# 16-bit replicated ids, quad-major features and a new step order in a fused recommendation tower

**Profile.** The page is one execution under the profiler, slowest core; times in us unless marked ns, Lnnn a source line. Parts: engine busy times, 40 slices in busy tenths (PEclk is TensorE's granted clock), DMA queues, the critical chain, the costliest instruction groups (busy, mean ns, idle before and its releaser), DMA issues.

```text
span 429.3 us, 8292 instructions
## 1 busy us (share of the span) xinstructions
PE 375.5 (87%) x2993; PEld 359.3 (84%) x2993; DVE 235.2 (55%) x247; ACT 187.4 (44%) x347; POOL 282.6 (66%) x308
## 2 busy tenths in 40 slices
PE   3567789941999999999999999999999999999756
PEld 3566789941989998999899999999899989999656
DVE  6477638930148913793359624981489137932201
ACT  7465253630424652366236633565246533662211
POOL 6777777777777777777777777777777777300020
PEclk9888899995999999999999999999999999999969
DMA  8995223334214367332524473449533963200220
GB/s 221 255 225 135 66 77 115 87 76 144 58 49 120 80 82 143 110 91 76 145 70 118 90 110 87 124 90 84 122 122 90 92 117 110 71 7 2 60 43 1
DMA packets 35630, 42.54 MB, mean 99 GB/s; under 512 B 19668, under 2 KB 28557, under 8 KB 35616
## 3 DMA queue, kind: packets, MB, share of 16 engines
q1 hardware_dynamic: 25699, 23.17, 27.3%
q0 software_dynamic: 9376, 19.04, 16.3%
q10 hardware_dynamic: 540, 0.15, 0.2%
HBM read 36.57 MB, written 5.76 MB: 99 GB/s over the span
## 4 chain that ended last, share of the span: by engine, by line
PE 73%; POOL 7%; DMA 6%; issue 5%; DVE 3%; SPq 3%; ACT 2%; ACTq 1%; DVEq 0%; POOLq 0%
PE ps_g L419 22%; PE ps_s L388 14%; PE ps_s L390 13%; PE ps_m L431 9%; POOL gathered L355 7%; PE ps_t L400 6%; PE ps_m L439 6%; DMA gathered<-tbl_dram,ids_now 5%; DVE one_hot L656 2%; SPq L259 2%; ACT feats L546 2%; PE ps_m L447 1%; DMA z_last<-z 1%; PE ps_s L481 1%; ACTq L259 1%
## 5 line engine op out<-in xcount | busy, mean ns | idle before, releaser
L355 POOL DMA_INDIRECT gathered<-tbl_dram,ids_now x288 | 278.0, 965 | 89.4 <-issue 83.2
L656 DVE TENSOR_TENSOR one_hot<-ids_rep,ps_r 125x1280 fp32r<-125x1280 int32 (+1 forms) x144 | 178.8, 1300 | 12.3 <-PE ps_s L390 10.8
L388 PE MATMUL ps_s<-one_hot,table_hi 125*128 125x256 f32 x624 | 163.4, 298 | 9.0 <-DVE table_lo L718 3.2
L390 PE MATMUL ps_s<-one_hot,table_lo 125*128 125x256 f32 x624 | 156.6, 287 | 0.0
L388 PEld LDWEIGHTS ps_s<-one_hot,table_hi 125*128 125x128 f32 x624 | 122.2, 196 | 11.9 <-issue 6.3
L390 PEld LDWEIGHTS ps_s<-one_hot,table_lo 125*128 125x128 f32 x624 | 122.4, 196 | 0.0
L541 DVE COPY z<-ps_g 108x416 f32<-108x416 f32 x64 | 37.8, 590 | 137.9 <-PE ps_g L419 137.5
L419 PE MATMUL ps_g<-feats 128*108 128x104 f32 x1024 | 104.5, 259 | 6.4 <-ACT feats L546 6.4
L419 PEld LDWEIGHTS ps_g<-feats 128*108 128x108 f32 x1024 | 101.4, 175 | 9.5 <-ACT feats L546 8.0
L546 ACT ACTIVATE feats<-ps_t 128x512 f32<-128x512 f32 (+1 forms) x80 | 92.4, 1156 | 24.8 <-PE ps_t L400 24.8
L546 ACT ACTIVATE feats<-ps_s 128x256 f32<-128x256 f32 x72 | 50.1, 695 | 84.2 <-PE ps_s L390 79.6
(11 more groups left out here) (44 smaller groups left out, 83.2 us busy)
## 6 DMA issues: line engine op xcount, KB each, us to landing
ids_rep<-ids_selected_dram SPq DMA_DIRECT2D x21, 384.0 KB, 11.9
z_dram<-z SPq DMA_DIRECT2D x28, 175.5 KB
gathered<-tbl_dram,ids_now POOLq DMA_INDIRECT x288, 2.5
table_raw<-tbl_dram SPq DMA_DIRECT2D x6, 448.0 KB
table_raw<-tbl_dram SPq DMA_DIRECT2D x3, 560.0 KB
packed<-z_dram SPq DMA_DIRECT2D x56, 29.2 KB
packed<-z_dram SPq DMA_DIRECT2D x28, 26.0 KB
z_last<-z SPq DMA_DIRECT2D x6, 87.8 KB
```

What stands on the lines that cost most here:

```text
L355: pool.indirect_dma_start(gathered[:, j, s, :], None, tables[GATHERED[s]], bass.IndirectOffsetOnAxis(ids_now[:, j, s:s + 1], 0),).then_inc ...
L388: pe.matmul(ps_s[:, i % 2, 0:CHUNK], table_hi[:, rows, :], picks, start=(first + b == 0), stop=False)
L390: mm = pe.matmul(ps_s[:, i % 2, 0:CHUNK], table_lo[:, rows, :], picks, start=False, stop=(first + b == BLOCKS[i] - 1))
L656: dve.tensor_tensor(one_hot[:, at % SET_RING, 0:n * CHUNK].rearrange("p (b s) -> p b s", b=n), ids_rep[0:RP, i, :].unsqueeze(1).broadcast_ ...
```

**Timings so far.**

| | before |
|---|---|
| median of 3 runs | 431.31 us (430.59 to 433.22) |
| profiled execution: its own time | 431.18 us |
| profiled execution: span | 429.3 us |
| PE busy | 375.5 us (87%) |
| DVE busy | 235.2 us (55%) |
| ACT busy | 187.4 us (44%) |
| POOL busy | 282.6 us (66%) |
| mean granted TensorE clock | 0.96 |
| ids_rep DMAs (384 KB each), x21: median from issue to landing | 11.9 us |
| gathers, x288: median from issue to landing | 2.5 us |

**Reference program.**

```python
e = jnp.stack([tbl_0[ids[:, 0]], ..., tbl_26[ids[:, 26]]], axis=1)   # 2048 x 27 x 128
xactions = jnp.einsum('bfd,bgd->bfg', e, e)
z = xactions[:, _TRIL_I, _TRIL_J]          # np.tril_indices(27, k=-1): 351 pairs
h = jnp.concatenate([z, dense_ctx], axis=1)   # 2048 x 367
h = jnp.maximum(h @ W_top1 + b_top1, 0.0)     # 512
h = jnp.maximum(h @ W_top2 + b_top2, 0.0)     # 256
y = h @ W_top3                                # 1
```

**Patch.**

- The ids of the selected tables are loaded once as 32-bit numbers, narrowed to 16 bits by VectorE, stored to DRAM (`ids16`), and replicated from there: 192 KB for each DMA of three tables in place of 384 KB. These DMAs are issued by ScalarE, each behind the copy of its third selected table, in place of by SyncE at the start of its turn.
- `feats` is laid out [quad, feature, sample] in place of [sample, feature], a product is 104 x 104 in place of 108 x 104, and the pairs are packed by other spans (25 rows of 13, and a rest of 26 in three reads in place of one of 13).
- The steps are reordered: turn1 4 stands before products 5 to 7 and, in the last chunk, behind them and layer3; in the first chunk the transposes come one select later.
- In the last chunk the stores and loads of tile 0 are shared between SyncE and GpSimd, and the layers' outputs go to `h1` and `h2`, since `ids_rep` is now too small for them.

```diff
 NQ_TILE = TILE // QUAD
-MS = QUAD * NF
 NG1 = NF - 1
+MS = QUAD * NG1
...
-KPARTS = [(0, 9), (9, 18), (18, 26)]
+KPARTS = [(0, 9), (9, 18), (18, 25)]
 KC = len(KPARTS)
 DENSE_ROWS = [(0, 11), (11, 16), (16, 16)]
 REST = KC - 1
-KROWS = [SPAN * (r1 - r0) + d1 - d0 + SPAN * (c == REST)
+N_REST = SPAN + 12 + 1
+KROWS = [SPAN * (r1 - r0) + d1 - d0 + N_REST * (c == REST)
          for c, ((r0, r1), (d0, d1)) in enumerate(zip(KPARTS, DENSE_ROWS))]
-READS = [QUAD + (d1 > d0) + (c == REST) for c, (d0, d1) in enumerate(DENSE_ROWS)]
+READS = [QUAD + (d1 > d0) + 3 * (c == REST) for c, (d0, d1) in enumerate(DENSE_ROWS)]
...
-STEPS_0 = [("select", 0), ("turn0", 0), ("select", 1), ("turn0", 1), ("select", 2), ("turn0", 2), ("select", 3),
-           ("turn0", 3), ("select", 4), ("turn0", 4), ("select", 5), ("turn1", 0), ("select", 6), ("turn1", 1),
-           ("select", 7), ("select", 8), ("turn1", 2)] + PRODUCTS[0:4] + [("turn1", 3)] + PRODUCTS[4:8] + [
+STEPS_0 = [("select", 0), ("select", 1), ("turn0", 0), ("select", 2), ("turn0", 1), ("select", 3), ("turn0", 2),
+           ("select", 4), ("turn0", 3), ("select", 5), ("turn0", 4), ("select", 6), ("turn1", 0), ("select", 7),
+           ("turn1", 1), ("select", 8), ("turn1", 2)] + PRODUCTS[0:4] + [("turn1", 3)] + PRODUCTS[4:8] + [
            ("turn1", 4)] + PRODUCTS[8:]
 
-STEPS = [("select", 0), ("select", 1), ("turn0", 0), ("select", 2), ("turn0", 1), ("select", 3), ("turn0", 2),
-         ("select", 4), ("turn0", 3), ("select", 5), ("turn0", 4), ("select", 6), ("turn1", 0), ("select", 7),
-         ("turn1", 1), ("select", 8), ("turn1", 2), ("layer1", 0), ("turn1", 3)] + PRODUCTS[0:2] + [
-         ("layer1", 1)] + PRODUCTS[2:5] + [("layer2", 0)] + PRODUCTS[5:8] + [("turn1", 4)] + PRODUCTS[8:12] + [
-         ("layer3", 0)] + PRODUCTS[12:]
-
-STEPS_LAST = STEPS + [("last1", 0), ("last2", 0), ("last3", 0), ("last1", 1), ("last2", 1), ("last3", 1)]
+SELECTS = [("select", 0), ("select", 1), ("turn0", 0), ("select", 2), ("turn0", 1), ("select", 3), ("turn0", 2),
+           ("select", 4), ("turn0", 3), ("select", 5), ("turn0", 4), ("select", 6), ("turn1", 0), ("select", 7),
+           ("turn1", 1), ("select", 8), ("turn1", 2), ("layer1", 0), ("turn1", 3)] + PRODUCTS[0:2] + [
+           ("layer1", 1)] + PRODUCTS[2:5] + [("layer2", 0)]
+
+STEPS = SELECTS + [("turn1", 4)] + PRODUCTS[5:12] + [("layer3", 0)] + PRODUCTS[12:]
+
+STEPS_LAST = SELECTS + PRODUCTS[5:8] + [("layer3", 0), ("turn1", 4)] + PRODUCTS[8:] + [
+              ("last1", 0), ("last2", 0), ("last3", 0), ("last1", 1), ("last2", 1), ("last3", 1)]
...
+    rest = [SPAN + e for e in range(SPAN)] + [NG1 * f + NG1 - 1 for f in range(1, 13)] + [NG1 * NG1 - 1]
+    return [NF * r + e for r in range(r0, r1) for e in range(SPAN)] + rest * (c == REST)
...
+LAST_BY_POOL = [[0, 4, 2], [0, 0, 4]]
+
+ONE_HOT_AFTER = [3, 8, 13]
...
-        ids_rep = sb("ids_rep", [P, N_SELECTED, CHUNK], I32)
+        ids_rep = sb("ids_rep", [P, N_SELECTED, CHUNK], I16)
+        ids_wide = sb("ids_wide", [N_SELECTED * CHUNKS, CHUNK], I32)
+        ids_narrow = sb("ids_narrow", [N_SELECTED * CHUNKS, CHUNK], I16)
...
-        feats = sb("feats", [P, CHUNK, NF])
+        feats = sb("feats", [P, NQ, NF, QUAD])
...
-        h_last = ids_rep[:].bitcast(F32)
+
+        ids16 = nc.dram_tensor("ids16", (N_SELECTED, BATCH), I16, kind="Internal").ap()
...
         def store_z(eng, to, of, s, done):
 
-            eng.dma_start(to[s].rearrange("(f g) u -> f g u", g=NG1), of[s * NF:(s + 1) * NF, s]).then_inc(done, 16)
+            eng.dma_start(to[s].rearrange("(f g) u -> f g u", g=NG1), of[s:MS:QUAD, s]).then_inc(done, 16)
...
         def load_rest(eng, to, cols, of, done):
 
-            eng.dma_start(to[KROWS[REST] - SPAN:KROWS[REST], REST, cols],
-                          of[:, SPAN:2 * SPAN, :].rearrange("s a u -> a s u")).then_inc(done, 16)
+            at = KROWS[REST] - N_REST
+            eng.dma_start(to[at:at + SPAN, REST, cols], of[:, SPAN:2 * SPAN, :].rearrange("s a u -> a s u")
+                          ).then_inc(done, 16)
+            last_column = of[:, NG1:SPAN * NG1, :].rearrange("s (f g) u -> f g s u", g=NG1)[:, NG1 - 1]
+            eng.dma_start(to[at + SPAN:at + N_REST - 1, REST, cols], last_column).then_inc(done, 16)
+            eng.dma_start(to[at + N_REST - 1:at + N_REST, REST, cols],
+                          of[:, NG1 * NG1 - 1:NG1 * NG1, :].rearrange("s a u -> a s u")).then_inc(done, 16)
...
-            def load_ids_rep(k):
-                for q in range(N_SELECTED // IDS_PIECE):
-                    i = q * IDS_PIECE
-                    sp.wait_ge(one_hot_made, NS * (k - 1) + sets_through(i + IDS_PIECE - 1))
-                    src = ids_selected[i:i + IDS_PIECE, bass.ds(k * CHUNK, CHUNK)]
-                    sp.dma_start(ids_rep[:, i:i + IDS_PIECE, :], src.partition_broadcast(P)
-                                 ).then_inc(ids_rep_loaded[q], 16)
...
                 sp.wait_ge(z_stored, 16 * QUAD * (k + 1))
+                load_rest(sp, packed, slice(0, CHUNK), z_dram, packed_ready)
                 for c in range(KC):
                     for s in range(QUAD):
                         load_spans(sp, packed, 0, z_dram, c, s, packed_ready)
-                load_rest(sp, packed, slice(0, CHUNK), z_dram, packed_ready)
...
-            load_ids_rep(1)
             pack(0)
             with sp.Fori(1, CHUNKS - 1) as k:
-                load_ids_rep(k + 1)
                 pack(k)
...
+                store_z(sp, z_last[j], z_half[j], 0, z_last_stored[j])
+                store_z(sp, z_last[j], z_half[j], 1, z_last_stored[j])
+                sp.wait_ge(z_last_stored[j], 16 * (2 + j))
+                sp.wait_ge(z_last_by_pool[j], 16 * (2 - j))
+                load_rest(sp, packed_last, cols, z_last[j], last_ready[j][REST])
+                for s in range(QUAD):
+                    load_spans(sp, packed_last, j * TILE, z_last[j], 0, s, last_ready[j][0])
                 if j == 0:
-                    for s in range(QUAD):
-                        store_z(sp, z_last[j], z_half[j], s, z_last_stored[j])
-                    sp.wait_ge(z_last_stored[j], 16 * QUAD)
-                    for c in range(KC):
-                        for s in range(QUAD):
-                            load_spans(sp, packed_last, j * TILE, z_last[j], c, s, last_ready[j][c])
-                else:
-                    store_z(sp, z_last[j], z_half[j], 0, z_last_stored[j])
-                    store_z(sp, z_last[j], z_half[j], 1, z_last_stored[j])
-                    sp.wait_ge(z_last_stored[j], 16 * 3)
-                    sp.wait_ge(z_last_by_pool, 16)
-                    for s in range(QUAD):
-                        load_spans(sp, packed_last, j * TILE, z_last[j], 0, s, last_ready[j][0])
-                load_rest(sp, packed_last, cols, z_last[j], last_ready[j][REST])
...
-            pool.wait_ge(z_by_act, BANKS // 2 * CHUNKS)
-            pool.wait_ge(z_by_dve, BANKS // 2 * CHUNKS)
-            store_z(pool, z_last[1], z_half[1], 3, z_last_by_pool)
-            pool.wait_ge(z_last_stored[1], 16 * 3)
-            pool.wait_ge(z_last_by_pool, 16)
-            for s in range(QUAD):
-                load_spans(pool, packed_last, TILE, z_last[1], REST, s, last_by_pool)
+            for j in range(TILES):
+                pool.wait_ge(z_by_act, BANKS // 2 * (CHUNKS - 1) + BANKS_TILE // 2 * (j + 1))
+                pool.wait_ge(z_by_dve, BANKS // 2 * (CHUNKS - 1) + BANKS_TILE // 2 * (j + 1))
+                if j == 0:
+                    store_z(pool, z_last[j], z_half[j], 2, z_last_by_pool[j])
+                store_z(pool, z_last[j], z_half[j], 3, z_last_by_pool[j])
+                pool.wait_ge(z_last_stored[j], 16 * (2 + j))
+                pool.wait_ge(z_last_by_pool[j], 16 * (2 - j))
+                if j == 0:
+                    for s in range(QUAD):
+                        load_spans(pool, packed_last, j * TILE, z_last[j], 1, s, last_by_pool[j][1])
+                for s in range(2 if j == 0 else 0, QUAD):
+                    load_spans(pool, packed_last, j * TILE, z_last[j], REST, s, last_by_pool[j][REST])
...
                 for u in range(BANK_QUADS):
-                    s0 = (n * BANK_QUADS + u) * QUAD
-                    four = feats[:, s0:s0 + QUAD, :]
+                    four = feats[:, n * BANK_QUADS + u, :, :].rearrange("p f s -> p (f s)")
                     out = ps_g[0:MS, n % G_RING, u * QUAD * NG1:(u + 1) * QUAD * NG1]
-                    mm = pe.matmul(out, four.rearrange("p s f -> p (s f)"), four[:, :, 1:NF], start=True, stop=True)
+                    mm = pe.matmul(out, four[:, 0:MS], four[:, QUAD:QUAD + MS], start=True, stop=True)
...
-                                       h_last[:, c, j * TILE:(j + 1) * TILE], start=(c == 0), stop=(c == N1 - 1))
+                                       h1[:, c, j * TILE:(j + 1) * TILE], start=(c == 0), stop=(c == N1 - 1))
...
```

(81 more changed lines are left out.)

**Forecast.** It took TensorE to bound the kernel from about 106 us on, with GpSimd's gathers close below and pacing it after the change. Its sum was 431.3 - 12.5 - 4 (tail) = about 415 us, range 407 to 424 us.

**Effect.** Faster: a run takes 3.2% less time than it did.

The changed kernel takes 417.38 us (median of 4 runs, 415.78 to 419.09) against 430.95 us before (429.78 to 433.22). The ratio is 0.968, with a 95% interval of 0.9623 to 0.9736. The profiled execution has a span of 415.6 us against 429.3, 13.7 us less, at the same mean clock (0.96).

The account below looks back on a forecast made before the run.

Parts of the forecast that it names:

- limit (the gathers' pace): After the change, GpSimd's 36 gathers per chunk, about 1.25 us apart, would pace TensorE at 45.0 us per chunk.
- first term: Chunk 1, TensorE idle 13.96 us until 105.62 us behind three 384 KB replications: 9 to 12 us would come back.
- pace of TensorE: Later chunks: hidden 0.76 us feats wait and 0.4 us from narrower products bring 45.7 us to about 44.5 per chunk.
- start of the last chunk: turn1 3, at 384.4 us before, would start 11 to 14 us earlier, once its gathers land near 370 to 373 us.
- tail: After the last chunk's gathers: tile 0's twelve loads on two queues win 2 to 4 us, reordering about 1 us more.
- the 3% of the prediction: Product matmuls: 104 in place of 108 weight columns may take some 3% off 2.27 us for 24 matmuls.
- The 16-bit operand changes nothing: One-hots: their 16-bit operand was expected to change nothing that the prediction could price.
- the issues on ScalarE should be absorbed by shorter feats copies: ScalarE: DMA issues, under 1 us each, would be absorbed by shorter feats copies with runs of four.
- The way to slower: Selects: ScalarE's issues and slower comparisons cost 2 us in seven chunks, stall stays: about 437 us; slower by over 1%: 0.04.

**Why the prediction was right in its time, and which steps missed.**

The prediction was 415 us, 407 to 424; 417.38 us were measured. Its direction, its limit (the gathers' pace) and its first term held. Its pace of TensorE and the start of the last chunk were mis-sized on the cautious side, and its tail missed on the other side. That these misses nearly cancel is luck.

**The main cause of the outcome.** TensorE had fallen behind the gathers, and the change brings it up to them, where it stops. It does so in two ways: the stall of chunk 1 is mostly gone (the first products of chunk 1 start at 100.52 us in place of 110.83), and TensorE's own work per chunk fell from 45.7 to 43.7 us. With the ids part alone (16-bit, spread, issued by ScalarE) the kernel took 422.63 us against 430.93, with everything but the ids part 418.51 us, with both 417.38 us. That the gathers' pace is now the limit is shown by leaving out two of a chunk's 36 gathers, which take 45.0 us to issue: the changed kernel then took 409.94 us and ran at 43.7 us per chunk, while the kernel before, with the same gathers left out, stayed at 430.33 us.

**Why the two parts do not add.** Alone they win 8.3 and 12.4 us, together 13.6. By the traces of these kernels (which add up to 8.5, 10.6 and 13.7 us), 2.5 us of the difference are lost up to chunk 1, which the ids part alone reaches 8.2 us earlier, the rest alone 4.6 us and both 10.3 us, and 2.8 us in the tail, where the changed kernel met the lower clock for longer. From chunk 1 to the last the rest wins 5.2 us alone and 5.1 us with the ids part: it would win 12 us (six times 2.0), and alone it loses half of that to gathers that land late behind 384 KB replications, with the ids part to GpSimd's pace. So a kernel that kept a stall of 10.20 us in chunk 1 came within 1.1 us of the changed one, and its 418.51 us lie in the predicted range as well: the total alone does not bear out the prediction's main term, the stall; the stretches do.

**"Three replications of 384 KB keep the gathers in the DMA engines; 9 to 12 us of the 14 us stall come back."** Right: chunk 1 is reached 10.3 us earlier. In the kernel before, the three were issued from 86.85 to 89.8 us and took 8.0 to 15.7 us to land; the last, issued at 89.4, took 15.7 and landed near 105 us, and TensorE's transposes started at 105.62. The gathers for these transposes have no landing in that trace, but they have one in the trace of the kernel before with two gathers fewer per chunk, with a stall of 13.84 us at the same place: 11.5 to 14.9 us after their issue, in place of the usual 2.5. With the bytes halved and the burst kept the stall was 4.76 us (424.68 us in all), with the bytes kept and the burst spread no wait for gathers at that place was over 3.3 us (425.63 us). The Trainium skill, DMA: Bandwidth & Descriptors, section Queues, rings and completion order, says that a DMA's semaphore increment is a strongly ordered write that lands only behind all earlier writes of the same DMA engine, across its queues.
**"TensorE would need about 44.5 us per chunk."** Too high; it is 43.7 us, 2.0 us less than before and not 1.2. By the chains, from the start of layer 1 to the end of the products 23.4 us became 22.0, and from there through the selects 22.3 us became 21.7. Of the first 1.4 us, 0.7 us is the product matmuls (12.5 us per chunk became 11.8; 24 of them took 2.27 us and take 2.20, which is the 3% of the prediction and 0.4 us for 128, and the last groups of a chunk gave another 0.3), and 0.7 us is the wait for `feats` behind turn1 4. The 0.6 us in the selects was not in the sum. The chain before has a one-hot between a chunk's last products and the next selects:

```profile
173.72 3.14 PE ps_g L419 x32
...
177.40 1.49 DVE one_hot L656
```

This piece is gone after the change, where the third one-hot set is made after product 13 and not after 15. That link was read from the chains only, and neither it nor the layout, the 104 columns or the order of the steps was tried by itself.

**"So the gathers at 45.0 us would pace it, and turn1 3 of the last chunk starts 11 to 14 us earlier."** The mechanism is right, and this is the step that kept the total right although the pace was mis-sized: whatever TensorE gains beyond the gathers' pace is lost again. The figure of 45.0 us does not follow from the starts that the prediction gave for it, 4.2 to 368.8 us for 288 gathers: these average 1.27 us, 45.7 us per chunk, since GpSimd waits for staged ids early in the run (6.2 us in all). Later gathers do start 1.25 us apart (in the kernel before at 77.33 and, five gathers on, at 83.58 us). The size of the gain was low: 15.4 us, by the first transposes of turn1 3, after and before:

```profile
368.82 0.60 PE L410 MATMUL ps_t<-ident,gathered 128*128 128x128 f32 x4
```

```profile
384.24 0.60 PE L400 MATMUL ps_t<-ident,gathered 128*128 128x128 f32 x4
```

**"In the tail, 2 to 4 us from the shared queues and about 1 us from the order."** This term missed. From the first products of the last chunk to the end the kernel before took 44.5 us, the changed one 46.2. Windows of the last stretch (stretch, its us, busy PE, PEld, DVE, ACT, POOL, then the granted clock), first of the changed kernel, then of the changed kernel with fewer gathers:

```profile
390.00:395.00 5.00, 2.34 (x11) 2.18 (x12) 0.00 (x0) 0.00 (x0) 0.54 (x1) 0.75 0.29 70
395.00:400.00 5.00, 2.98 (x14) 2.69 (x13) 0.00 (x0) 0.40 (x2) 2.41 (x4) 0.50 0.23 41
400.00:405.00 5.00, 4.19 (x18) 3.92 (x19) 0.61 (x2) 0.74 (x3) 0.00 (x0) 0.50 0.09 13
405.00:410.00 5.00, 5.00 (x26) 5.00 (x27) 0.16 (x1) 0.34 (x2) 0.00 (x0) 0.54 0.00 0
```

```profile
380.00:385.00 5.00, 1.74 (x15) 1.32 (x13) 0.73 (x2) 0.52 (x1) 2.40 (x5) 0.94 0.32 65
385.00:390.00 5.00, 4.63 (x20) 4.34 (x20) 0.00 (x0) 0.00 (x0) 0.00 (x0) 0.50 0.18 45
390.00:395.00 5.00, 3.31 (x17) 3.25 (x16) 0.00 (x0) 1.14 (x4) 2.40 (x4) 0.54 0.22 31
395.00:404.50 9.50, 6.05 (x49) 5.67 (x48) 1.53 (x6) 1.15 (x4) 0.00 (x0) 1.00 0.01 1
```

TensorE waits 2.8 us for the loads of tile 0, and from about 393 us until shortly before 410 it runs at the lower of its two clock levels, 1.2 GHz: through tile 0's layers and most of tile 1's first, although it is busy for all of the 5.00 us from 405 on. The kernel before spends about 7 us of its tail at that level (granted 0.91, 0.50 and 0.90 in the three stretches of 5 us from 405 to 420 us). The second kernel, whose tail has the same code, is back at 2.4 GHz for tile 1, and its tail takes 404.5 - 361.35 = 43.2 us; the kernel without the ids part, again with the same tail, takes 418.7 - 375.03 = 43.7 us. So the tail's code is worth about 1 us (44.5 to 43.2 or 43.7), and in the profiled execution the clock took back an estimated 2.5 to 3 us, the difference from 46.2. The new queues do bring tile 0 forward: its last2 starts 30.7 us behind the first products in place of 33.0. It cannot start sooner because ScalarE, as before, first issues four loads of tile 1 (3.16 us) and only then makes tile 0's relus, for which last2 waits 2.13 us. The Trainium skill, TensorE: Matmul & The Clock Gate, section What's actually happening, says that "the default state is throttled, and activity releases the throttle"; the windows agree in that the fall follows the wait of 2.8 us, and the release follows busy TensorE, in the changed kernel only shortly before 410 us.

**"The 16-bit operand changes nothing; the issues on ScalarE should be absorbed by shorter feats copies."** Right: one-hots 1300 and 1301 ns. The copies fell by half, 1156 to 556 ns and 695 to 384 ns. They were not needed for it: with the long copies, 16-bit ids and ScalarE's issues the pace was still 45.7 us per chunk.

**The way to slower** (ScalarE's issues and slower comparisons hold up the selects by 2 us a chunk, and the stall stays) did not come: with ScalarE's issues the pace stayed at 45.7 us, and the one-hots cost the same. Its price does not follow from its terms as they stand either: seven times 2 us on 431.3 gives 445 us, and the 437 us of the prediction come out only with the 1.2 us per chunk that TensorE was to win set against it.

**What to carry to other kernels.**

When a slow engine works behind a steady producer, write down both paces and the distance between them: gains in the slow engine's work and gains in a single stall are drawn from the same distance, so they need not add, and the producer's pace caps their sum. Here a test that makes only the producer faster tells at once which side bounds: it moved the kernel before by nothing and the changed one by 7.4 us. Split a total by stretches before it is called explained: here either part alone gave most of it. A large broadcast is best halved or spread before its consumers are tuned, as here it delayed small transfers that were needed at once; and a shorter tail of small, dependent matmuls can be lost to TensorE's clock.

**What the runs showed of the hardware.**

- Replications of 384 KB in a burst took 8.0 to 15.7 us to land, and gathers issued beside such a burst took 11.5 to 14.9 us in place of the usual 2.5. Replications of 192 KB, spread out, landed in 4.7 us (median).
- ScalarE's copies to `feats` cost 2.3 to 2.7 ns per element into single floats 108 bytes apart (the kernel before), and 1.1 to 1.5 ns into runs of four floats (1156 to 556 ns for 512 elements at most, 695 to 384 ns for 256). The Trainium skill, SBUF — State Buffer, section Door 1: The DMA port swizzle, says in its note on cachelines that consecutive accesses to one 16-byte line go at full bandwidth and that each crossing to a new line pays; the runs of four floats are 16 bytes, and the halved copies agree.
- A float32 product with 104 in place of 108 weight columns and a moving operand without gaps took 91.7 in place of 94.6 ns per matmul instruction (2.20 and 2.27 us for 24). Which of the two made it was not tried apart.
- Two kernels whose tails have the same code ran tile 1's layers at 2.4 GHz (granted clock 1.00 from 395 us to the end, with two gathers fewer per chunk) and most of the first of them at 1.2 GHz (0.54 from 405 to 410 us, the changed kernel); their tails took 43.2 and 46.2 us.
